# Scale search: the squares of two steps summed in one VectorE pass of 2048 values, with six error buffers, and three small buffers laid over dead ones

## The edit

`ERRORS` goes from 5 to 6. VectorE skips the even step of each pair; at the odd step it sums both, in one instruction over two neighbouring error buffers (2048 values a partition), writes both columns of `ss_errors`, and counts up by two. What ScalarE waits for is written as before. Three small buffers lose space of their own: half of `gat_last_out` lies over `gat_last_heads`, the row `thought` of the broadcast feed-forward over the first row of `bf_wide`, and `lw_small` over a part of `lw_kcq`.

```diff
-    ERRORS = 5
+    ERRORS = 6
...
     def dve_slot(self, dve, i):
         nc = self.nc
         n = i - self.SUM
-        if 0 <= n < self.STEPS:
+        if 0 <= n < self.STEPS and n % 2:
             g, s = self.tile_and_shrink(n)
+            at = (n - 1) % self.ERRORS
             dve.wait_ge(self.squared, 2 * n + 2)
-            nc.vector.tensor_reduce(self.errors[:, g % 2, :, s],
-                                    self.blocks(self.error[:, n % self.ERRORS, :]),
-                                    AX.X, ALU.add).then_inc(self.summed, 1)
+            nc.vector.tensor_reduce(self.errors[:, g % 2, :, s - 1:s + 1].rearrange("p b k -> p k b"),
+                                    self.error[:, at:at + 2, :].rearrange("p k (b j) -> p k b j", j=BLOCK),
+                                    AX.X, ALU.add).then_inc(self.summed, 2)
...
-        last_out = st.sbuf("gat_last_out", [1, 2, HF])
+        last_out = (st.sbuf("gat_last_out", [1, HF])[:], last_heads[0:1, :])
...
-        line = st.sbuf("bf_line", [1, 2, D])
-        thought = line[:, 0, :]
-        normed = line[:, 1, :]
-        bc1 = thought
+        normed = st.sbuf("bf_normed", [1, D])[:]
...
         wide = st.sbuf("bf_wide", [P, D])
+        thought = bc1 = wide[0:1, :]
...
-        small = st.sbuf("lw_small", [P, H * R])
         pair_rows = kcq[:, 0, 0:2 * D].rearrange("p (k d) -> p k d", k=2)
+        small = kcq[:, 0, 2 * D:4 * D]
```

More of the change, by code:

```diff
@@ L922, in _ @@
                         act.wait_ge(last_own, 5)
-                        nc.scalar.activation(last_out[:, 1, :], last_out[:, 1, :], ACT.Exp).then_inc(last_a, 1)
+                        nc.scalar.activation(last_out[1], last_out[1], ACT.Exp).then_inc(last_a, 1)
             @block.vector
@@ L1012, in last_row @@
                             dve.wait_ge(last_mm, 3)
-                            chain.done(nc.vector.tensor_tensor(last_out[:, 0, :], psum[0:1, SPREAD, :],
+                            chain.done(nc.vector.tensor_tensor(last_out[0], psum[0:1, SPREAD, :],
                                                                bvec[0:1, 1, :], ALU.add))
-                            chain.done(nc.vector.tensor_scalar(last_out[:, 1, :], last_out[:, 0, :], 0.0, None, ALU.min))
+                            chain.done(nc.vector.tensor_scalar(last_out[1], last_out[0], 0.0, None, ALU.min))
                     rounds(l, lambda k: search.slots(search.dve_slot, dve, k), ((invert_and_copy, 0), (mask_scores, 1)),
@@ L1053, in _ @@
                         dve.wait_ge(last_a, 3)
-                        chain.done(nc.vector.scalar_tensor_tensor(last_out[:, 0, :], last_out[:, 1, :], -1.0,
-                                                                  last_out[:, 0, :], ALU.add, ALU.max))
-                        chain.done(nc.vector.scalar_tensor_tensor(x_last, last_out[:, 0, :], gates[0:1, 0:1], x_last,
+                        chain.done(nc.vector.scalar_tensor_tensor(last_out[0], last_out[1], -1.0,
+                                                                  last_out[0], ALU.add, ALU.max))
+                        chain.done(nc.vector.scalar_tensor_tensor(x_last, last_out[0], gates[0:1, 0:1], x_last,
                                                                   ALU.mult, ALU.add))
@@ L1619, in small_quarter @@
                     act.wait_ge(small_mm, 4)
-                    nc.scalar.activation(small[:], psum[:, 0:2, :].rearrange("p a n -> p (a n)"),
+                    nc.scalar.activation(small, psum[:, 0:2, :].rearrange("p a n -> p (a n)"),
                                          ACT.Copy).then_inc(small_ready, 1)
```

## What the kernel has to compute

```python
SHRINKS = np.linspace(0.4, 1.0, 16)
wb = w.reshape(O, I // 64, 64)
amax = jnp.max(jnp.abs(wb), axis=-1, keepdims=True)
base = jnp.maximum(amax, 1e-08) / QMAX                      # QMAX = 15
for s in SHRINKS:
    scale = base * s
    deq = jnp.clip(jnp.round(wb / scale), -QMAX, QMAX) * scale
    err = jnp.sum((deq - wb) ** 2, axis=-1, keepdims=True)
    upd = err < best_err
    best_err = jnp.where(upd, err, best_err)
    best_scale = jnp.where(upd, scale, best_scale)
```

## The kernel as it stood

| | before |
|---|---|
| time, median of 3 | 1242.96 us (1238.43 to 1264.74) |
| profiled execution, its own time | 1247.99 us |
| span of its slowest core (core 4) | 1246.2 us |
| spans of its eight cores | 1226.6 to 1246.2 us |
| busy: PE, DVE, ACT, POOL | 892.6, 907.1, 664.8, 400.7 us |
| the sums of the search on DVE (L394) | 256 instructions, 299.9 us, first at 40.0 us, last at 837.5 us |
| the squares of the search on ACT (L358) | 512 instructions, 273.2 us |

### Profiler output for the unedited kernel

How to read it: one execution, slowest core, us unless ns; L and a number is a source line. 1 busy time by engine, 2 the same in 40 slices (tenths; PEclk the granted TensorE clock), 3 DMA queues, 4 the chain that set the end, 5 groups by cost and what they waited for, 6 DMA issues and landing times. The chain is left out here.

```text
span 1246.2 us, 15674 instructions; the slowest of 8 cores (1226.6 to 1246.2 us)
## 1 busy us (share of the span) xinstructions
PE 892.6 (72%) x5208; PEld 442.9 (36%) x5216; DVE 907.1 (73%) x1515; ACT 664.8 (53%) x1251; POOL 400.7 (32%) x378
## 2 busy tenths in 40 slices
PE   2677677887256677774989567788756786868947
PEld 1233333333122232222633223445425652326624
DVE  5647787587498969979797669878859696744750
ACT  2567545574374757655587355533565415843521
POOL 3511131221254435535563334200000007842900
PEclk9668787899577889987999689999878796968979
DMA  6200000001272221115810100001320003413500
GB/s 200 79 1 1 26 9 17 18 1 35 77 220 64 72 68 36 34 35 194 297 55 13 60 9 9 1 17 52 102 101 22 1 1 112 142 61 114 161 9 17
DMA packets 28683, 79.14 MB, mean 64 GB/s; under 512 B 6174, under 2 KB 7839, under 8 KB 24636
## 3 DMA queue, kind: packets, MB, share of 16 engines
q1 hardware_dynamic: 22188, 67.38, 16.6%
q10 hardware_dynamic: 6416, 10.76, 3.2%
HBM read 69.20 MB, written 0.52 MB: 56 GB/s over the span
## 5 line engine op out<-in xcount | busy, mean ns | idle before, releaser
L288 POOL TENSOR_SCALAR ss_below<-ss_unit 128x1024 uint8<-128x1024 f32 x256 | 287.6, 1124 | 470.1 <-PE psum L314 398.1
L311 PE MATMUL psum<-ss_stack,ss_minus 128*64 128x512 f16 x1024 | 236.4, 429 | 143.5 <-ACT ss_error L358 110.3
L394 DVE TENSOR_REDUCE ss_errors<-ss_error 128x16 f32<-128x1024 f32 x256 | 299.9, 1211 | 45.6 <-ACT ss_error L358 41.1
L358 ACT ACTIVATE ss_error<-psum 128x512 f32<-128x512 f32 x512 | 273.2, 606 | 79.5 <-PE psum L314 56.4
L314 PE MATMUL psum<-ss_below,ss_add 128*64 128x512 fp8e4 x1024 | 234.7, 424 | 0.0
L311 PEld LDWEIGHTS psum<-ss_stack,ss_minus 128*64 128x64 f16 x1024 | 69.0, 116 | 294.8 <-issue 231.7
L314 PEld LDWEIGHTS psum<-ss_below,ss_add 128*64 128x64 bf16 x1024 | 72.6, 120 | 31.0 <-issue 17.5
L2408 POOL CAST gq_ident<-ident 128x128 f16<-128x128 f32 x1 | 0.3, 292 | 229.8 <-POOLq L64 229.8
L776 PE MATMUL psum<-gat_probs_t,gat_feat 128*64 128x512 f32 (+1 forms) x128 | 52.8, 563 | 12.8 <-ACT gat_sum_t L888 12.8
L1959 DVE MAX8 th_top<-th_work 128x8 f32<-128x512 f32 x80 | 54.8, 685 | 0.1
L1961 DVE MATCH_REPLACE8 th_work<-th_top,th_work 128x512 f32<-128x512 f32 x80 | 54.0, 675 | 0.0
(11 more groups left out here) (461 smaller groups left out, 1835.8 us busy)
## 6 DMA issues: line engine op xcount, KB each, us to landing
ss_w<-in_w_quantised SPq DMA_DIRECT2D x16, 512.0 KB, 3.6
ss_stack<-ss_halves ACTq DMA_DIRECT2D x64, 128.0 KB, 2.6
bf_whole<-in_d_w SPq DMA_DIRECT2D x4, 1024.0 KB, 7.4
le_store<-in_d_w SPq DMA_DIRECT2D x4, 1024.0 KB
lw_wq<-in_Wq SPq DMA_DIRECT2D x4, 1024.0 KB, 7.2
out_weights<-in_Wo SPq DMA_DIRECT2D x4, 1024.0 KB, 7.1
ss_w<-in_w_quantised SPq DMA_DIRECT2D x4, 1024.0 KB, 4.8
ss_unit<-in_w_quantised SPq DMA_DIRECT2D x4, 1024.0 KB, 5.6
```

Source lines behind the costliest of these rows:

```text
L288: self.nc.gpsimd.tensor_scalar(self.below[:, n % self.RING, :], self.unit[:, g % self.UNITS, :], -1.0 / (FIRST + s), QMAX, ALU.mult, ALU.a ...
L311: nc.tensor.matmul(acc[half(row), :], self.minus[:], self.stack[:, g % self.UNITS, row, at], start=True, stop=False)
L358: self.nc.scalar.activation(self.error[:, n % self.ERRORS, k * 512:(k + 1) * 512], self.psum[:, self.bank_of[2 * n + k], :], ACT.Square, b ...
L394: nc.vector.tensor_reduce(self.errors[:, g % 2, :, s], self.blocks(self.error[:, n % self.ERRORS, :]), AX.X, ALU.add).then_inc(self.summed, 1)
```

## Timing with the edit

Run time stayed within half a per cent, down by 0.41%.

The changed kernel is faster by 0.4%: the ratio of its time to that of the kernel before is 0.9959, 95% interval 0.9941 to 0.9977. Of 1243 us this is 5.1 us (2.9 to 7.3). The medians of 20 runs each are 1241.70 us after and 1248.44 us before. They include disturbed runs, which the ratio leaves out, so the ratio is what counts. The 1242.96 us before the change, from which the prediction started, was the median of 3 runs.

What follows compares the result with a forecast made beforehand. No engine was taken to bound the kernel alone; VectorE counts only in dense stretches. Of 8 to 18 us saved there, 3 to 7 us were to lie on the path, later and earlier pieces cancelling: 1237 us, range 1222 to 1249 us.

Steps and rivals of the forecast that it cites:

- The forecast's gain: VectorE's sums in the search: one merged instruction per pair saves 8 to 18 us, of which 3 to 7 us shorten the kernel.
- the 40%: Estimated share of the saved VectorE time that lies on the kernel's path: 3 to 7 us of 8 to 18 us.
- the lump: A piece of a stage standing behind a merged pair in VectorE's program order comes up to 1.07 us later.
- the skipped step: A piece of a stage standing behind an even step no longer summed there comes 1.21 us earlier.
- the slower side that was forecast: Pairs just ahead of the chain's copies and maxima delay squares: 16 us more than the gain, 1259 us; over 2% slower: 0.05.
- The sixth buffer buys little: Search's error buffers: a sixth gains little, as they come free two at a time; no time was given.
- the small buffers nothing: The three small buffers laid over others keep their waits and add nothing to the time.

## Looking back

### Why the prediction was right or wrong

The forecast was 1237 us from 1243, that is 6 us less, with 1222 to 1249 us as the range and no change beyond 2% as the likeliest case. Measured were 5.1 us less (ratio 0.9959, 0.9941 to 0.9977) and a median of 1241.7 us. The size of the change was near, but by luck, for its cause was named wrongly.

- **The main cause.** The kernel is faster because VectorE no longer sums an even step right ahead of building the next group's units and choosing the scales. In the broadcast feed-forward that sum waited 2.91 us for late squares with the units and the stage's own state behind it; from the fourth hidden sum to the fourth state the stretch fell from 16.0 to 12.8 us, and the latent weights from 117.0 to 113.7 us. The kernel before with nothing changed but the units and the choice put ahead of the sum, all 256 sums single, took 0.9937 of before (0.9908 to 0.9965). The changed kernel with a single sum put back ahead of them, 96 merged pairs left, took 1.0105 (1.0072 to 1.0139), with the first of the two stretches back at 16.0 us and the latent weights at 115.7 us. That kernel is more than the old order, since a pair and a single sum then stand ahead of the units, 3.32 us instead of 2.25 us before.
- **The forecast's gain, a shorter instruction worth 8 to 18 us of VectorE time, of which 40% lie on the path.** The first half is right: the merged sum takes 2.278 us where 2.28 was forecast, three back to back take 6.67 us, which is 2.20 us from start to start ((6.67 - 2.28) / 2) as forecast, and the merging takes 7.5 us off VectorE's busy time in the sums (297.1 us with two separate sums at the odd step, 289.6 us merged), close to the 8 us at the lower end of what was forecast. The second half, the 40%, is the step that failed: with two separate sums at the odd step, the whole change but the merging, the kernel took 0.9972 (0.9940 to 1.0005) against 0.9959 with it, 1.6 us by the point values and not resolved, where 3 to 7 us were forecast for the merging. It shows as 1.1 us less in one stretch (the broadcast's last hidden sum to its last state, 13.9 to 12.8 us, of which the units' earlier start is 0.24 us) and 1.2 us more in another (the latent attention's fifth to ninth reciprocal, 54.0 to 55.2 us). The Trainium skill, VectorE: DVE Perf Modes, in its section on the fixed extra latency per instruction, says that many small tiles pay it each and a large one once; the trace agrees for VectorE's own time (two sums of 1024 last 2.42 us and one of 2048 lasts 2.28 us), and the kernel's time is another matter, since VectorE is busy for only 72% of the span.
- **The forecast let the lump and the skipped step cancel.** It took a piece behind a pair to come up to 1.07 us later, one behind a skipped step 1.21 us earlier, and set the balance at nothing. That is the other step that failed, and the more instructive one. They are two effects in different places, both larger than the merging. The skipped step came with gains of 3.2, 0.8 and 3.3 us in three stretches, the broadcast's last hidden sum to its last state, from there to the stage's end, and the latent weights (with two separate sums at the odd step still 2.1, 0.8 and 3.2 us). From the broadcast's last hidden sum to its last state it was not the 1.21 us of a sum that was saved, since eight steps are summed ahead of the units in both kernels, but the 2.91 us of waiting for late squares. The pairs cost 2.6 us at the end of the graph attention (47.0 to 49.6 us) and 2.3 us in the latent attention from its fifth to its ninth reciprocal (52.9 to 55.2 us). In each, 1.1 us is a piece of the stage's chain right behind a pair, as forecast: a reciprocal that followed a sum by 1.13 us followed the pair by 2.19 us. The rest comes as a later TensorE, which the forecast had no term for. With single sums in the latent attention alone the kernel took 0.9928 (0.9901 to 0.9954), and the 2.3 us were gone. So the slower side that was forecast, pairs just ahead of the chain's copies and maxima, is real, but smaller than the gain. The Trainium skill says something close (Perfetto Trace Analysis, Optimizing Scalar/DVE Operations): grouping can help if the engine is saturated, and where VectorE isn't saturated but causes bubbles on other engines, breaking instructions up may let work be completed sooner. The latent attention agrees, by the 2.3 us just given; VectorE was busy for 33.59 us of 50 us in a window of that stage before the change, and for 34.38 us after.
- **The sixth buffer buys little, the small buffers nothing.** Both together, with single sums, gave 0.9990 (0.9963 to 1.0017), and no stretch moved by more than 0.2 us; so this part was right as far as it was measured. With pairs ScalarE even waited longer for the sums, 18.6 instead of 10.2 us.
- **The level.** The forecast started from the median of 3 runs, 1242.96 us; 20 runs gave 1248.44 us. The start of the forecast times the measured ratio is 1237.9 us (1242.96 x 0.9959), so the distance from 1237 to 1241.7 us is that start and not the change.

What stays open: why the kernel with the sum put back is slower than before by as much as 13 us; why TensorE comes later behind some of the pairs; and, of the 5.1 us, an exact split by stretch, since the stretch with the weights' loading scatters by 2.7 us from one kernel's profiled execution to the next.

### What to carry to other kernels

When an instruction is merged with its neighbour, look first at what stands next to the two in program order, and only then at their durations: deferring the first half frees what was behind it from its wait, and doubling the second delays what is behind that. In this kernel a background sum cost most where a piece of the running stage's chain stood right behind it, and the next group's units were worth more ahead of a sum that waits for late data than behind it. Undo the merging and keep the order, then undo the order and keep the merging: the pair of runs tells which of them was the change. Check in the second that nothing else has grown with the order, as here, where a pair and a single sum came to stand together.

### What the runs showed of the hardware

Durations of neighbouring VectorE instructions overlap: a sum of 1024 lasts 1.21 us, but the next instruction starts 1.13 us after it (826.67 to 827.80 us), and behind the merged sum of 2.27 us the next starts after 2.19 us. Merging two back-to-back instructions therefore saved about 0.06 us of VectorE's time (2 x 1.13 less 2.20), not the 0.14 us that their durations suggest; over 128 pairs VectorE's busy time in the sums fell from 297.1 us to 289.6 us, which is 0.06 us each. The merged sum, with the outputs of neighbouring blocks 64 bytes apart in `ss_errors` as before and its two halves in neighbouring buffers, took the same 2.28 us as an instruction of the same 2048 values with another operation (L2165).
